# One plane of the row-sum accumulator added on GpSimd, three on DVE

## The edit

In the first pass GpSimd gets a stream of its own. For each chunk it adds plane 3 of the raw chunk to plane 3 of `acc`, 125 x 500; DVE adds planes 0 to 2, 125 x 1500. A semaphore `plane_summed` counts GpSimd's additions. The load that overwrites a raw buffer waits for both counts, and so does the fold at the end of a block.

```diff
@@ sync, load_chunk
                     if oph.p == 1:
                         sp.wait_ge(summed, sum_count)
+                        sp.wait_ge(plane_summed, sum_count)
@@ gpsimd
+            def sum_plane(ph, b, pos):
+                if pos == 0:
+                    return
+                plane = acc[0:P, C - 1]
+                pool.wait_ge(raw_loaded[pos % ph.raw], 16 * ph.loads(b, pos))
+                if pos == 1:
+                    pool.wait_ge(raw_loaded[0], 16 * ph.loads(b, 0))
+                    if not (isinstance(b, int) and b == 0):
+                        pool.wait_ge(rows_summed, b)
+                    nc.gpsimd.tensor_tensor(plane, raw[0:P, 0, C - 1], raw[0:P, 1, C - 1], ALU.add).then_inc(
+                        plane_summed, 2)
+                    return
+                pool.wait_ge(plane_summed, ph.chunks(b, pos) - 1)
+                nc.gpsimd.tensor_tensor(plane, plane, raw[0:P, pos % ph.raw, C - 1], ALU.add).then_inc(plane_summed, 1)
+
+            def stream(ph, b, first):
+                if ph.p == 1:
+                    for pos in range(K):
+                        sum_plane(ph, b, pos)
+
+            for ph in (A, B):
+                stream(ph, ph.start, True)
+                with pool.Fori(ph.start + 1, ph.end) as b:
+                    stream(ph, b, False)
@@ vector, sum_chunk
-                    nc.vector.tensor_tensor(acc[0:P], raw[0:P, 0], raw[0:P, 1], ALU.add).then_inc(summed, 2)
+                    nc.vector.tensor_tensor(acc[0:P, 0:C - 1], raw[0:P, 0, 0:C - 1], raw[0:P, 1, 0:C - 1],
+                                            ALU.add).then_inc(summed, 2)
                     return
                 dve.wait_ge(summed, ph.chunks(b, pos) - 1)
-                nc.vector.tensor_tensor(acc[0:P], acc[0:P], raw[0:P, pos % ph.raw], ALU.add).then_inc(summed, 1)
+                nc.vector.tensor_tensor(acc[0:P, 0:C - 1], acc[0:P, 0:C - 1], raw[0:P, pos % ph.raw, 0:C - 1],
+                                        ALU.add).then_inc(summed, 1)
                 if pos == K - 1:
                     dve.wait_ge(summed, ph.chunks(b, pos))
+                    dve.wait_ge(plane_summed, ph.chunks(b, pos))
                     nc.vector.tensor_tensor(acc[0:P, 0:2], acc[0:P, 0:2], acc[0:P, 2:4], ALU.add).then_inc(folded, 1)
```

More of the change, by code:

```diff
@@ L203, in gnn_kernel @@
     summed, folded, rows_summed = sem("summed"), sem("folded"), sem("rows_summed")
+    plane_summed = sem("plane_summed")
     first_half_saved, s_ready, part_saved = sem("first_half_saved"), sem("s_ready"), sem("part_saved")
```

## The computation

```
h = relu(layernorm(x))
x = x + relu(adj @ (item_feat @ W_item.T + b_item) + h @ W_user.T + b_user)
h = relu(layernorm(x))
r = adj.sum(axis=1) ** -0.5            # 0 where the sum is 0
x = x + ((r[:, None] * adj * r[None, :]) @ h) @ W.T + b
```

## The kernel as it stood

| | |
|---|---|
| median of 3 runs | 2452.58 us |
| the profiled execution's own span | 2446.5 us |
| PE busy | 2410.7 us (99%) |
| DVE busy | 2178.2 us (89%) |
| ACT busy | 1073.0 us (44%) |
| GpSimd busy | 0.7 us (7 instructions) |
| chain that ended last: PE / DVE / DMA / ACT | 82% / 6% / 6% / 3% |
| HBM traffic over the span | 313 GB/s |
| `a_lo` subtractions, DVE (L450) | 496, mean 2240 ns |
| additions to `acc`, DVE (L465) | 360, mean 2238 ns |

### One profiled run, no edit

One profiled execution on the slowest core, in us unless ns is written; L12 is line 12 of the kernel. 1 busy time (PEld: TensorE's weight loads), 2 busy tenths in 40 slices (PEclk: granted clock), 3 DMA queues, 4 the chain that ended last, 5 costly groups with the idle time before them and its releaser, 6 DMA issues.

```text
span 2446.5 us, 29098 instructions
## 1 busy us (share of the span) xinstructions
PE 2410.7 (99%) x9488; PEld 1725.1 (71%) x9488; DVE 2178.2 (89%) x1755; ACT 1073.0 (44%) x862; POOL 0.7 (0%) x7
## 2 busy tenths in 40 slices
PE   8999999999999999999999999999999999999998
PEld 4555555556777777777777777778888887777776
DVE  8999999999989899898889988898888888887887
ACT  2222222234233323323332333576666666666665
POOL 0000000000000000000000000000000000000000
PEclk9999999999999999999999999999999999999999
DMA  9888889897666667667666766899999999999997
GB/s 398 326 319 318 319 315 331 321 337 290 258 257 250 257 261 263 247 246 264 256 259 241 257 258 260 307 372 385 384 383 383 382 369 359 356 369 365 353 371 281
DMA packets 126748, 766.20 MB, mean 313 GB/s; under 512 B 14080, under 2 KB 17920, under 8 KB 126720
## 3 DMA queue, kind: packets, MB, share of 16 engines
q1 hardware_dynamic: 110880, 738.25, 79.2%
q10 hardware_dynamic: 15840, 27.60, 3.1%
HBM read 746.95 MB, written 18.84 MB: 313 GB/s over the span
## 4 chain that ended last, share of the span: by engine, by line
PE 82%; DVE 6%; DMA 6%; ACT 3%; issue 2%; DVEq 0%; SPq 0%; ACTq 0%
PE second_half_ps L632 13%; PE first_half_ps L632 13%; PE first_half_ps L647 8%; PE first_half_ps L640 7%; PE first_half_ps L642 7%; PE second_half_ps L640 7%; PE second_half_ps L642 7%; PE second_half_ps L647 7%; DMA raw<-adj 6%; DVE a_lo L450 4%; PE part_ps L647 3%; PE part_ps L640 3%; PE part_ps L642 3%; ACT a_hi L333 3%; DVE acc L465 1%
## 5 line engine op out<-in xcount | busy, mean ns | idle before, releaser
L450 DVE TENSOR_TENSOR a_lo<-raw,a_hi 125x2000 fp32r<-125x2000 f32 x496 | 1109.7, 2240 | 240.2 <-ACT a_hi L333 233.2
L333 ACT ACTIVATE a_hi<-raw 125x2000 fp32r<-125x2000 f32 x496 | 930.2, 1878 | 842.0 <-DMA raw<-adj 342.1
L465 DVE TENSOR_TENSOR acc<-acc,raw 125x2000 f32<-125x2000 f32 x360 | 805.5, 2238 | 6.9
L640 PE MATMUL first_half_ps<-a_hi,feat_lo 125*128 125x500 f32 x992 | 414.1, 417 | 8.7 <-ACT a_hi L333 8.7
L640 PE MATMUL second_half_ps<-a_hi,feat_lo 125*128 125x500 f32 x992 | 408.6, 412 | 4.2 <-ACT a_hi L333 3.8
L642 PE MATMUL first_half_ps<-a_hi,feat_hi 125*128 125x500 f32 x992 | 386.1, 389 | 0.0
L642 PE MATMUL second_half_ps<-a_hi,feat_hi 125*128 125x500 f32 x992 | 385.3, 388 | 0.0
L632 PE MATMUL first_half_ps<-raw,feat_f 125*128 125x500 f32 x832 | 363.4, 583 | 0.0
L632 PE MATMUL second_half_ps<-raw,feat_f 125*128 125x500 f32 x832 | 360.4, 582 | 0.0
L647 PE MATMUL second_half_ps<-a_lo,feat_hi 125*128 125x500 f32 x992 | 269.6, 393 | 9.5 <-DVE a_lo L450 9.1
L647 PE MATMUL first_half_ps<-a_lo,feat_hi 125*128 125x500 f32 x992 | 270.9, 395 | 7.8 <-DVE a_lo L450 5.8
(11 more groups left out here) (63 smaller groups left out, 910.6 us busy)
## 6 DMA issues: line engine op xcount, KB each, us to landing
raw<-adj SPq DMA_DIRECT2D x704, 1000.0 KB, 6.4
x_and_d<-x1d ACTq DMA_DIRECT2D x20, 258.0 KB, 6.3
x_in<-x_and_d ACTq DMA_DIRECT2D x20, 258.0 KB, 7.7
x_in<-xs ACTq DMA_DIRECT2D x20, 256.0 KB, 2.6
scaled_h<-res ACTq DMA_DIRECT2D x20, 256.0 KB, 2.2
stage<-scaled_h SPq DMA_DIRECT2D x20, 256.0 KB, 5.1
out<-res SPq DMA_DIRECT2D x20, 256.0 KB, 2.2
feat_f<-items SPq DMA_DIRECT2D x14, 256.0 KB, 9.7
```

What stands on the lines that cost most here:

```text
L333: nc.scalar.activation(a_hi[0:P, ph.split_slot(pos)], raw[0:P, pos % ph.raw], ACT.Copy).then_inc(a_hi_ready, 1)
L450: nc.vector.tensor_tensor(a_lo[0:P, s], raw[0:P, pos % ph.raw], a_hi[0:P, s].bitcast(f32), ALU.subtract).then_inc(a_lo_ready, 1)
L465: nc.vector.tensor_tensor(acc[0:P], acc[0:P], raw[0:P, pos % ph.raw], ALU.add).then_inc(summed, 1)
L640: nc.tensor.matmul(bank, feat_lo[0:P, slot, t], a_hi[0:P, s, t], start=opens and t == 0, stop=False)
```

## Measured

The edit cost 3.6% of the run time.

The change makes the kernel slower: 2539.99 us median of 4 runs (2538.38 to 2543.55), against 2452.52 us of the kernel before, timed beside it. The ratio is 1.0365, with a 95% interval of 1.0353 to 1.0377. The profiled execution's span grows from 2446.5 to 2536.6 us, by 90.1 us.

The account below looks back on a forecast made before the run. PE was taken to bound the first pass, until GpSimd's additions hold DVE up: +83 us in 8 blocks and +67 in 12, in sum +150; two thirds of it, +100 us, gives 2553 us, range 2450 to 2640.

Parts of the forecast that it names:

- The bound: First pass: PE bounds every block; DVE stands 2.5 us behind it in the first 8 blocks, 7.4 in the other 12.
- The saving: DVE's additions: dropping 500 of 2000 columns takes about 0.52 us from each, 9.9 us from a block's 19.
- Exclusion: SBUF reads in the first pass: DVE instructions with two SBUF inputs and GpSimd's reading ones block each other.
- The price: GpSimd's addition of 500 columns: no measured duration, so bounds of 0.68 and 1.20 us, about +5 and +150 us in sum.
- high case: First pass, 1.20 us per GpSimd addition: DVE loses 0.68 us net each; +83 us in 8 blocks, +67 in 12.
- The sum: First pass: two thirds of +150 us, as some GpSimd additions fall into DVE's waits or PSUM work: +100 us.
- The path: First-pass blocks: DVE's lengthened busy time, once above PE's, sets the block: 76.7 us in the first 8, 90 in the others.
- The new waits: Loads and folds waiting on `plane_summed`: cost little, as GpSimd has a whole chunk's 3.3 us for each addition.

## Looking back

### Why the prediction was right

The main cause is that GpSimd's addition and DVE's two-input instructions cannot read SBUF at the same time. A GpSimd addition holds a DVE instruction that comes behind it for up to 1.11 us, and over all 380 it took 0.80 us of DVE's time each, for the 0.50 us of busy time that it saved. DVE's results then reach PE late. The kernel went from 2452.52 to 2539.99 us; with GpSimd's additions left out and DVE's three planes kept it took 2445.55 us.

- The bound. The prediction said that PE bounds both halves of the first pass, with DVE 2.5 us per block behind it in the first 8 blocks and 7.4 us in the other 12, so that relieving DVE wins nothing. Right: with DVE relieved and GpSimd idle the kernel took 0.9983 (0.9973 to 0.9993) of the time before.
- The saving. 0.52 us per DVE addition: the mean fell from 2238 ns to 1717 ns in that same kernel.
- Exclusion. It expected that the engines exclude each other. Right: an 8-column DVE subtraction that takes 0.17 us undisturbed took 1.24 us beside GpSimd, and DVE's additions reached 2.81 us instead of 1.70. With GpSimd adding only its own plane to itself, and nobody waiting for it, the kernel still took 2478.01 us and DVE's additions reached 2.59 us. With all waits kept and GpSimd mostly writing, it took 2445.74 us.
- The price. As GpSimd's duration it took bounds of 0.68 and 1.20 us, and in its high case let DVE lose the whole 1.20 us per addition. GpSimd's addition takes 1.24 us undisturbed, a little over the higher bound. Against the kernel without GpSimd's additions DVE is busy 2291.0 - 1987.2 = 303.8 us longer, over 380 additions 0.80 us each, so a third of the high case's price wasn't paid.
- The sum. It took two thirds of a high case of +150 us, as some additions would fall into DVE's waits: +100 us, 2553 us in all. Measured were 87.5 us, 2539.99. Its high case was 10.4 us a block in the first 8 and 5.6 in the others. In the traces a block grew by 5.4 and 4.1 us, about half and three quarters: with two thirds of each, the term of the first 8 blocks was sized too high, that of the others too low. In time that is 41.9 us by the end of the first 8 and 49.3 us in the other 12; the second pass, untouched, stayed at 893.2 us against 894.3.
- The path, and luck in the number. The prediction let a block take the longer of PE's and DVE's busy time. With the measured 0.80 us in place of 1.20 that working loses 0.28 us net per addition and 5.3 us a block. As an estimate this gives +2.8 us for each of the first 8 blocks (63.8 + 5.3 against 66.3), 23 us together, and nothing in the other 12 (77.0 + 5.3 against 84.4). In these 12 DVE was in fact busy for 82.1 us a block, less than the 84.4 us that a block took before, and the block still grew by 4.1 us. PE was idle there for 35.1 us in place of 1.4, of which 28.7 us were waits for the high part `a_hi` that ACT writes; ahead of one of them ACT had itself waited 6.68 us for a short DVE instruction, which took 1.15 us in place of 0.17. So single results that come late cost PE time even where DVE's average leaves slack, and the prediction had no term for that. It took its third off the total and not off the price per addition; that the total came near 87.5 us is partly luck.
- The new waits. It said that loads and folds that wait for GpSimd cost little. Right for the waits alone, which cost nothing measurable; with the same shortened GpSimd instruction, 2478.01 us without them and 2483.17 us with them. What they cost beside additions of the full length wasn't separated.
- What it left out. PE's clock. Of the 90.1 us that the span grew, PE was idle for 58.6 more (94.4 against 35.8) and busy for 31.5 more with the same 9488 matmuls. After a 3.75 us wait of PE for DVE's `a_lo` the granted clock was 0.50 (the 1.2 GHz level) for about 6 us, and 7 fp32 matmul records in that stretch took 5.19 us, 0.74 each, where 5 just before took 2.26 us, 0.45 each. In steps of 10 us up to 1650 us the clock's shortfall adds up to 25.5 us; before, no such step was under full speed. That the clock causes these 31.5 us is read from the trace and was not isolated by a run.

The Trainium skill, "GPSIMD Engine Reference", section 3.1, gives 4497 ns for an fp32 addition of 2048 columns, by estimate 2.2 ns a column. The runs agree within 5%: from 250 to 500 columns the undisturbed addition grew from 712 to 1237 ns, 2.1 ns a column.

### What to carry to other kernels

Moving a share of two-input work from DVE to GpSimd doesn't share the load where DVE's own work has two SBUF inputs: each column moved saved DVE 1.04 ns and held it for up to 2.2 ns. Before moving it, read which engine bounds the stage: here PE did, and the whole possible gain was 0.17%. An engine that is busy for 91% or 96% of a stage, as DVE was, isn't spare capacity to be disturbed. A hold of 1 us on it can reach the bounding engine as a stall, directly or through a third engine, even where the busy times add up to less than the bound; and here a stall of 3.75 us was followed by matmuls at half clock.

### What the runs showed of the hardware beyond that

- GpSimd adds a 500-column plane to itself in 1.02 us, with a second operand in another tile in 1.15 us, and with the operand in the raw buffer in 1.24 us. The hold on DVE is each time 0.13 to 0.18 us shorter than the instruction.
- DVE instructions with one SBUF input aren't held: the 80 statistics instructions of `x_in` took 267 to 282 ns in the change (273 to 290 before), and `s_t`, with one input in PSUM and one in SBUF, 664 to 679 ns (669 to 672 before).
- GpSimd's memset of 492 columns took 0.51 us, and DVE's two-input additions kept to 1.75 us or less beside it.
